# A feed-forward stage of a vision kernel: one relu cast in three and the output rounding move from VectorE to GpSimd, and the last chunk's activation moves to VectorE

### What is the reference?

```python
q_mul = lambda x: _float_quantize(x, 5, 2)
q_acc = lambda x: _float_quantize(x, 5, 10)

def _qlinear(x, W, b):
    y = q_acc(jnp.einsum('bsk,nk->bsn', q_mul(x), q_mul(W)))
    return q_acc(y + q_mul(b))

h = jax.nn.relu(_qlinear(x, W1, b1))     # 96 -> 384
y = _qlinear(h, W2, b2)                  # 384 -> 96
...
t = t + _L1_attn_ref(_ln_t(t), ...)
t = t + _L1_ffn_ref(_ln_t(t), ...)
```

### What was edited?

In every chunk but the last, GpSimd takes over the cast of block 1 to 8 bits, with a semaphore of its own (`h8p_ok`) that ScalarE and TensorE wait for. GpSimd also adds the bias of the second product to `y16`, in front of its residual sum. In the last chunk GpSimd casts nothing, ScalarE only copies, and VectorE does bias, relu and cast of all three blocks.

```diff
 # GpSimd
+            def hidden(t, m):
+
+                if m != 1 or t == NCH - 1:
+                    return
+                e.wait_ge(h16b_ok, (FF - 1) * t + 2)
+                if t >= 2:
+                    e.wait_ge(y_mm, t - 1)
+                e.tensor_copy(h8[:, t % 2, 1, :], h16[:, (FF * t + 1) % 2, :], saturate=False).then_inc(h8p_ok, 1)
+
             def ffn_out(t):
 
+                e.wait_ge(y16_ok, t + 1)
+                e.tensor_scalar(y16, y16, b2q[:, 0:1], None, ALU.add).then_inc(y16b_ok, 1)
                 e.wait_ge(y16b_ok, t + 1)
...
             run({"qk": qk, "strip": strip_part, "tok_t": rstd, "tok_split": tok_split,
-                 "ln2": lambda t: rstd(NCH + t), "ffn_out": ffn_out})
+                 "ln2": lambda t: rstd(NCH + t), "hidden": hidden, "ffn_out": ffn_out})
 # TensorE
             def ffn_out(t):
-                e.wait_ge(h8_ok, FF * (t + 1))
+                e.wait_ge(h8_ok, 2 * (t + 1) + (1 if t == NCH - 1 else 0))
+                e.wait_ge(h8p_ok, min(t + 1, NCH - 1))
 # ScalarE
             def hidden(t, m):
                 f = FF * t + m
                 e.wait_ge(hid_mm, f + 1)
-                e.wait_ge(h8_ok, max(f - 1, 0))
+                if m == 1:
+                    e.wait_ge(h8_ok, 2 * t)
+                elif m == 2:
+                    e.wait_ge(h8_ok, 2 * t + 1)
+                elif t:
+                    e.wait_ge(h8p_ok, t)
                 h = h16[:, f % 2, :]
                 copy(h, hid_ps[m][:, 0:CP]).then_inc(h16_ok, 1)
-                if m < FF - 1:
+                if m < FF - 1 and t < NCH - 1:
 # VectorE
             def hidden(t, m):
                 f = FF * t + m
                 h = h16[:, f % 2, :]
+                if m == 1 and t < NCH - 1:
+                    return
                 if m == 0 and t >= 2:
                     e.wait_ge(y_mm, t - 1)
-                if m == FF - 1:
+                if m == 0 and t < NCH - 1:
+                    e.wait_ge(h16b_ok, (FF - 1) * t + 1)
+                else:
                     e.wait_ge(h16_ok, f + 1)
-                if m < FF - 1:
-                    e.wait_ge(h16b_ok, (FF - 1) * t + m + 1)
-                else:
                     e.tensor_scalar(h, h, b1q[:, m:m + 1], 0.0, ALU.add, ALU.max).then_inc(h16c_ok, 1)
-                    e.wait_ge(h16c_ok, t + 1)
+                    e.wait_ge(h16c_ok, t + 1 + (m if t == NCH - 1 else 0))
                 e.tensor_copy(h8[:, t % 2, m, :], h, saturate=False).then_inc(h8_ok, 1)
-
-            def ffn_bias(t):
-                e.wait_ge(y16_ok, t + 1)
-                e.tensor_scalar(y16, y16, b2q[:, 0:1], None, ALU.add).then_inc(y16b_ok, 1)
```

More of the change, by code:

```diff
@@ L314, in build @@
         names = """
-         abs_ok sum_mm sc_ok wmax_ok wmax_mm z_ok2 wsc_ok w_flat_in back_ok x_in0 x_in1 x_in2 x_in3 w_dm_in w_qk_in w_in const_ok dm_pad_ok wqk_pe wqk_ok wt_pe wch_ok wcl_ok tap_ok tapd_ok ring_ok comb_ok
+         abs_ok sum_mm sc_ok wmax_ok wmax_mm z_ok2 h8p_ok wsc_ok w_flat_in back_ok x_in0 x_in1 x_in2 x_in3 w_dm_in w_qk_in w_in const_ok dm_pad_ok wqk_pe wqk_ok wt_pe wch_ok wcl_ok tap_ok tapd_ok ring_ok comb_ok
          quant_ok quant_ok2 prep_pe prep_ok bias_ok
@@ L325, in build @@
         S = {n: ctx.enter_context(nc.semaphore(n)) for n in names.split()}
-        (abs_ok, sum_mm, sc_ok, wmax_ok, wmax_mm, z_ok2, wsc_ok, w_flat_in, back_ok, x_in0, x_in1, x_in2, x_in3, w_dm_in, w_qk_in, w_in, const_ok, dm_pad_ok, wqk_pe, wqk_ok, wt_pe, wch_ok, wcl_ok, tap_ok, tapd_ok, ring_ok, comb_ok,
+        (abs_ok, sum_mm, sc_ok, wmax_ok, wmax_mm, z_ok2, h8p_ok, wsc_ok, w_flat_in, back_ok, x_in0, x_in1, x_in2, x_in3, w_dm_in, w_qk_in, w_in, const_ok, dm_pad_ok, wqk_pe, wqk_ok, wt_pe, wch_ok, wcl_ok, tap_ok, tapd_ok, ring_ok, comb_ok,
          quant_ok, quant_ok2, prep_pe, prep_ok, bias_ok,
@@ L1391, in _ @@
                  "residual": residual, "tok_t": tok_transpose, "tok_n": tok_n, "gram_sum": gram_sum, "chain": chain,
-                 "attn": attn, "ln2": ln2, "ln2_n": ln2_n, "hidden": hidden, "ffn_bias": ffn_bias})
+                 "attn": attn, "ln2": ln2, "ln2_n": ln2_n, "hidden": hidden})
 _INS = ["x", "L0_conv_w_qkv", "L0_conv_b_qkv", "L0_conv_w_dm", "L0_conv_b_dm", "L0_conv_bias_table",
```

### What did one profiled run look like?

The page is one execution under the profiler, slowest core; times in us unless marked ns, Lnnn a source line. Parts: engine busy times, 40 slices in busy tenths (PEclk is TensorE's granted clock), DMA queues, the critical chain, the costliest instruction groups (busy, mean ns, idle before and its releaser), DMA issues.

```text
span 298.9 us, 5550 instructions; the slowest of 8 cores (296.2 to 298.9 us)
## 1 busy us (share of the span) xinstructions
PE 261.9 (88%) x2115; PEld 172.2 (58%) x2115; DVE 215.5 (72%) x518; ACT 134.5 (45%) x256; POOL 69.1 (23%) x100
## 2 busy tenths in 40 slices
PE   1997969899998699996998888989999997999883
PEld 0434546655666355774676467668888654554541
DVE  2586699954988678878688966576778552579962
ACT  0048132654661425233234554447666520077882
POOL 8502000211211201221112020042222321134442
PEclk9997798999999799999799995779999999999998
DMA  6720000000000000000000000000000000000111
GB/s 164 192 54 2 0 1 0 2 0 2 1 0 0 2 0 2 2 0 0 2 0 0 2 2 1 3 0 2 4 0 2 3 2 0 0 3 23 48 39 54
DMA packets 3682, 4.62 MB, mean 15 GB/s; under 512 B 2246, under 2 KB 3303, under 8 KB 3607
## 3 DMA queue, kind: packets, MB, share of 16 engines
q1 hardware_dynamic: 3656, 4.27, 5.7%
HBM read 3.07 MB, written 1.20 MB: 14 GB/s over the span
## 4 chain that ended last, share of the span: by engine, by line
PE 48%; DVE 31%; issue 7%; ACT 5%; POOL 5%; DMA 2%; POOLq 0%; DVEq 0%; ACTq 0%
PE bank L685 11%; PE bank L597 7%; PE bank L757 6%; PE bank L786 6%; PE bank L775 5%; PE bank L664 3%; POOL trs L574 3%; DVE pl L1149 3%; DVE al L1286 2%; DVE exw L1277 2%; DMA x<-in_x 2%; DVE rx L1149 2%; DVE tst L1307 2%; PE bank L646 2%; DVE mx L1260 2%
## 5 line engine op out<-in xcount | busy, mean ns | idle before, releaser
L685 PE MATMUL bank<-qkh,wch 128*98 128x419 f16 x156 | 55.8, 358 | 0.1
L685 PE MATMUL bank<-qkl,wch 128*98 128x419 f16 x156 | 55.3, 354 | 0.0
L685 PE MATMUL bank<-qkh,wcl 128*98 128x419 f16 x156 | 55.1, 353 | 0.0
L568 POOL TENSOR_TENSOR qkl<-pl,qkh 128x465 f16<-128x465 f32 x18 | 19.5, 1084 | 107.9 <-ACT qkh L876 107.9
L1291 DVE TENSOR_TENSOR vl<-bank,vh 100x388 f16<-100x388 f32 x49 | 25.2, 558 | 11.6 <-ACT vh L876 11.4
L832 PE MATMUL bank<-w1t 96*128 96x384 bf16 x156 | 31.6, 326 | 0.0
L597 PE MATMUL bank<-x 96*128 96x512 bf16 x73 | 25.0, 498 | 6.5 <-DMA x<-in_x 6.5
L685 PEld LDWEIGHTS bank<-qkh,wch 128*98 128x98 f16 x156 | 20.2, 129 | 12.0 <-issue 3.1
L973 ACT ACTIVATE ex<-ex,sc 98x392 f32<-98x392 f32 x12 | 7.5, 623 | 40.3 <-DVE ex L1263 40.3
L685 PEld LDWEIGHTS bank<-qkh,wcl 128*98 128x98 f16 x156 | 20.2, 129 | 9.4
L685 PEld LDWEIGHTS bank<-qkl,wch 128*98 128x98 f16 x156 | 20.1, 129 | 7.7
(11 more groups left out here) (194 smaller groups left out, 539.6 us busy)
## 6 DMA issues: line engine op xcount, KB each, us to landing
out<-xo SPq DMA_DIRECT2D x7, 168.0 KB, 2.1
ah<-in_L_conv_w_dm SPq DMA_DIRECT2D x1, 600.2 KB
pl<-in_L_conv_w_dm SPq DMA_DIRECT2D x1, 600.2 KB, 13.0
x<-in_x SPq DMA_DIRECT2D x1, 504.0 KB, 5.6
x<-in_x SPq DMA_DIRECT2D x1, 336.0 KB, 6.2
x<-in_x SPq DMA_DIRECT2D x2, 168.0 KB, 7.1
ws<-in_L_ffn_W SPq DMA_DIRECT2D x2, 144.0 KB
ws<-in_L_conv_w_qkv SPq DMA_DIRECT2D x1, 108.0 KB
```

The lines of the kernel that those rows point to most:

```text
L568: e.tensor_tensor(qkl[:, k, :], pl[:, k, :], qkh[:, k, :], ALU.subtract).then_inc(qk_lo, 1)
L685: last = e.matmul(conv_bank(gg), wt[:, weight(k, part), y * 2 * NO:(y + 1) * 2 * NO], rhs, start=(part == 0 and y == 0 and term == 0), sto ...
```

### What were the times without the change?

| | |
|---|---|
| time, median of 3 runs | 299.63 us (299.44 to 299.98) |
| the profiled execution's own time, and its span | 300.61 us, 298.9 us |
| busy over the span: PE, DVE, ACT, POOL | 88%, 72%, 45%, 23% |
| busy from 270 to 280 us: PE, DVE, ACT, POOL | 8.59, 9.15, 7.80, 4.67 us |
| VectorE's cast of a block to 8 bits (L1383), mean | 0.381 us |
| ScalarE's copy of a block from PSUM, its relu (L1024), means | 0.537 us, 0.670 us |
| VectorE's part in block 2's activation (L1381), mean | 0.332 us |
| GpSimd's power in `rstd` (L574), residual sum (L586), means | 1.035 us, 1.031 us |
| from the end of GpSimd's power to VectorE's cast of block 0, turns 2 to 5 of the chain | 1.71, 1.96, 1.95, 1.35 us |

### What did the forecast say?

A loop of waits through GpSimd's power and VectorE's work was taken to bound the feed-forward turns. 2.0 - 0.9 + 0.5 gave near +1.6 us, taken as +1.5: 301.1 us, between 299.7 and 303.0; slower 0.73.

### What happened to the run time?

New time over old: 1.0201, so slower.

The changed kernel took 306.05 us (median of 4 runs, 305.82 to 306.31) beside 299.81 us for the kernel before: a ratio of 1.0201, 95% interval 1.0167 to 1.0234. It is 6.2 us slower, where 1.5 us slower was forecast.

What follows compares the result with a forecast made beforehand.

Steps and rivals of the forecast that it cites:

- VectorE only looks full: Feed-forward turns: casts and bias run while GpSimd computes rstd, so removing two (about 0.7 us a turn) only lengthens VectorE's wait.
- a second way from the power to the cast of block 0: Feed-forward turns: GpSimd's cast (0.6 us), ScalarE's copy (0.54) and relu (0.67), with hand-overs 1.94 us.
- two middle turns stay as they are: Turns 3 and 4: the old way took about 1.95 us against the new 1.94, so each adds 0.
- the last power ends 0.8 us later: GpSimd's last power: turns 2 to 5 add 0.2, 0, 0 and 0.6 us, so it ends 0.8 later.
- ScalarE's copy of block 0 of the last chunk but one comes 2 us late: ScalarE's copy, at 285.04 before, now starts behind the last power and GpSimd's cast, at about 287.0.
- The last chunk wins 0.9 us: Last chunk: two relus of 0.67 us leave ScalarE, part of VectorE's work for them is exposed; 0.9 us won.
- The two biases at the end cost 0.5 us: End: two biases in series with the residual sums, each about 0.6 us on GpSimd for 0.33 on VectorE; +0.5.
- The forecast's other case: GpSimd's cast takes 0.45 us or less and hides; last chunk's two relus won, only biases paid; about 299.0 us.

### Why was the prediction right in direction and wrong in size?

The main cause: the bias addition is over four times as long on GpSimd as on VectorE (1.42 us for 0.33), and with more work on GpSimd instructions of the two engines lengthen each other where they meet. Over the part of the change that wins 0.9 us (the last chunk's activation on VectorE, ratio 0.9969 alone), casting one block of three on GpSimd alone brings the kernel to 1.0123, adding the output bias on GpSimd alone to 1.0156, and both to 1.0201. Of the 6.2 us, 3.3 are lost before ScalarE copies the last chunk and 2.8 behind that.

- *VectorE only looks full, and taking two instructions off it gives nothing, as it waits for GpSimd's power.* Right: VectorE's idle time in front of the normalisation grew from 0.32 to 0.93 us in the middle turns.

- *GpSimd's cast takes 0.6 us and opens a second way from the power to the cast of block 0, 1.94 us long.* Right in the main: the cast took 0.55 us, and the way was 1.95 us in the last of these turns, in which VectorE has no attention sum left, and 2.17 in the first. In the last turn it cost the forecast 0.6 us, with some luck: TensorE's second product, for which VectorE's cast waits too, ended within 0.05 us of ScalarE's relu. In the two turns between, VectorE's cast came 2.00 us behind the power, 0.15 us after the relu was done; there VectorE's own product of two tiles (0.92 us for 0.80) set the time by a small margin.

- *So two middle turns stay as they are, and the last power ends 0.8 us later.* This failed. The power ended 2.27 us later, because the forecast took every other instruction of the turn at its old length. A middle turn grew by 0.29 us: 0.10 from the end of the power to the cast of block 0 (2.00 for 1.90), and 0.19 from there to the end of the next power (3.11 for 2.92). The first turn with the cast lost 0.3 us in that second place, and as much again since ScalarE started its copy 0.38 us behind the cast there (0.09 in later turns; why is open). Unchanged instructions of both engines became longer where they met: VectorE's product of two SBUF tiles from 0.80 to 0.92 us, GpSimd's residual sum from 1.03 to 1.27, its two `rstd` instructions from 0.27 and 1.04 to 0.32 and 1.16. In a turn of the kernel with only the last two biases back on VectorE, those two took 0.23 and 1.04 us, and it was VectorE's cast beside them that grew, from 0.39 to 0.75.

- *ScalarE's copy of block 0 of the last chunk but one comes 2 us late.* It came 3.5 us late: the mechanism was right, and the excess is that of the step before.

- *The last chunk wins 0.9 us.* Right alone (0.9 us, the end of the profile 8.81 us for 9.57), and lost in company: VectorE's first cast of that chunk met GpSimd's residual sum and took 1.16 us for 0.38.

- *The two biases at the end cost 0.5 us.* This was the worst-sized term: 1.40 us each for 0.33, 2.1 us for both. The estimate of 0.6 us came from a copy and a cast, and an addition is another instruction: at the end of a kernel, with nothing beside it, a copy of that tile took 0.56 us on GpSimd and the addition 1.42. With the last two biases alone put back on VectorE the ratio fell from 1.0201 to 1.0143, 1.7 us.

- Not in the forecast at all: behind a TensorE wait of 1.65 us the granted clock was 0.50 (1.2 GHz) for over 3 us, and the product that the second to last output waits for took 1.33 us instead of 0.73. Before the change the wait there was 0.82 us and the clock stayed at 1.00 (2.4 GHz).

The forecast's sum was 2.0 us for the late copy, less 0.9 for the last chunk, plus 0.5 for the two biases. The 2.0 became 3.5 and the 0.5 became 2.1. The remaining 0.5 of the 6.17 us that the last stage grew by is the last chunk, which should have won 0.9: its blocked cast lost 0.8 and its slower product 0.6, which accounts for it, though no run takes these two apart. The forecast's other case, in which the cast hides and only the biases are paid, comes to 299.2 us by its own terms (299.63 - 0.9 + 0.5) and not to 299.0.

That VectorE and GpSimd block each other is shown by a pair of runs in which only the time of one instruction changed. With the cast on GpSimd and the bias on VectorE, the residual sum ran into VectorE's product of two SBUF tiles (1.30 us for 0.56) and the turn was 5.38 us; with that sum held until VectorE has cast block 0 and goes on to its statistics, which it reads from PSUM, the product took 0.56 us and the turn 5.11. The kernel's time stayed the same (1.0123 and 1.0121), as the held sum delayed other engines in later turns. At the end of a kernel, with nothing else running, VectorE's cast took 0.39 us alone and 1.20 beside the sum. The Trainium skill, SBUF — State Buffer, § SBUF: two separate sides, says that VectorE and GpSimd share a pair of SBUF ports under an exclusive lock, which the one that starts first holds for its whole instruction: an instruction of VectorE in a two-port mode contends with one of GpSimd, and one with two SBUF inputs contends with one of GpSimd that reads SBUF. The traces agree where a residual sum meets a cast (1.16 us, ending 0.25 us behind the sum) or the product of two tiles (1.30 us, ending 0.41 us behind it). They do not agree for the bias on GpSimd: the product took 0.92 us when it started 0.12 us behind a bias of 1.41 us, and ended 0.37 us before it did; here the measurement decides.

By the Trainium skill, GPSIMD Engine Reference, § 4.1 Engine selection, an operation with one input runs on GpSimd at roughly line rate. The copies and the cast agree (0.55 us for 448 columns), the addition of a bias does not (1.42 us); here the measurement decides.

The trace of the kernel before held the sign of the blocking: VectorE's product of two tiles took 0.56 us in the first turns, in which GpSimd had no residual sum to do, and 0.80 in the later ones, in which it had:

```profile
267.77 0.56 DVE L1367 TENSOR_TENSOR q<-zn,trs 112x384 fp8e5<-112x384 f32 x1
...
271.69 1.03 POOL L586 TENSOR_TENSOR xo<-x,strip 96x448 f32<-96x448 f32 x1
...
272.34 0.80 DVE L1367 TENSOR_TENSOR q<-zn,trs 112x384 fp8e5<-112x384 f32 x1
```

### What carries over to other kernels?

Before work moves from VectorE to GpSimd, look in the trace for one VectorE instruction with two durations, and see whether the longer one lies beside GpSimd: there the two engines hold each other up, and here a move lengthened instructions of both. Take GpSimd's price from the same kind of instruction at nearly the same width, since here a copy was 0.55 us and an addition of a bias 1.42 on the same tile. Where an engine gets work that pushes its next instruction back, ask what that instruction will now lie beside.

### What did the runs show of the hardware that was not expected?

- On GpSimd, adding a per-partition bias to 96 x 448 took 1.42 us in 16 bits and 1.40 in 32, with a constant 1.32, on 224 columns 0.84; the sum of two tiles 1.03 us; a copy or a cast 0.55.
- A bias on GpSimd does not hold VectorE for all its profiled length. VectorE's product of two SBUF tiles took 0.92 us when it started 0.12 us after the bias, and 0.56 us when it started 0.63 us after it, though the bias ran on beside it.
- Two moves to GpSimd cost less together (2.32% over the winning part) than the sum of each alone (1.54% and 1.87%), as each shifts the residual sum to another neighbour in the trace.
